# Row sums of the softmax inverted on GpSimd, one power of minus one for a pair of heads

### Which function is being tuned?

```python
def _mha(s, t, kv_w, q_w, o_w, o_b, mask):          # B=4, 256 rows, H=16, D=64
    k, v = jnp.split(s @ kv_w, 2, axis=-1)
    q = t @ q_w
    k, v, q = (_heads(k), _heads(v), _heads(q))
    scores = jnp.einsum('bhqd,bhkd->bhqk', q, k) * D ** (-0.5)
    scores = jnp.where(mask[:, None] == 0, -1e9, scores)
    attn = jax.nn.softmax(scores, axis=-1)
    o = jnp.einsum('bhqk,bhkd->bhqd', attn, v)
    ...
    return o @ o_w + o_b
def step(t, p):                                      # six times
    t = _mha(tn, tn, skv, sq, sow, sob, tgt_mask) + t        # tn = _ln(t, norm_g, norm_b)
    t = _mha(src, tn, ckv, cq, cow, cob, src_mask) + t
    t = t + (jax.nn.relu(tn @ w1 + b1) @ w2 + b2)            # tn = _ln(t, pg, pb)
```

### What does the change do?

The two reciprocals of a pair leave VectorE's program, in the layers and ahead of them. GpSimd waits until the exponentials of both heads are done, raises the four columns of sums (two heads, two row tiles) to the power of minus one in one instruction, waits for that, and then makes the four scalings. A tile of minus ones is set once at the start. The reciprocals of the three nets at the end stay on VectorE.

```diff
--- before.py
+++ after.py
@@ -316,6 +316,7 @@
         min_u = sb("min_u", [P, 4, RT])
         row_sum = sb("row_sum", [P, 4, RT])
         row_inv = sb("row_inv", [P, 4, RT])
+        minus_one = sb("minus_one", [P, 2, RT])
         bn = sb("bn", [P, B, RT, 6])
         mean_var = sb("mean_var", [P, B, RT, 2])
         var_eps = sb("var_eps", [P, B, RT])
@@ -377,7 +378,7 @@
         attw_loaded, mlp_loaded = sem("attw_loaded"), sem("mlp_loaded")
         ident_zeroed, ident_ready = sem("ident_zeroed"), sem("ident_ready")
         cw_zeroed, neg_ready, none_ready = sem("cw_zeroed"), sem("neg_ready"), sem("none_ready")
-        half_ready = sem("half_ready")
+        half_ready, one_ready = sem("half_ready"), sem("one_ready")
         scores_ready, turned_ready, att_ready, proj_ready = (
             sem("scores_ready"), sem("turned_ready"), sem("att_ready"), sem("proj_ready"))
         out_ready, out_taken = sem("out_ready"), sem("out_taken")
@@ -981,12 +982,6 @@
                         op0=ALU.add, op1=ALU.min, accum_out=min_u[:, slot, r:r + 1])
                 d.then_inc(shifted, 1)
 
-            def invert(seg, s, j):
-                slot = 2 * (s % 2) + j
-
-                dve.wait_ge(exp_done, seg.pair(s) * 2 + j + 1)
-                nc.vector.reciprocal(row_inv[:, slot, :], row_sum[:, slot, :]).then_inc(inv_ready, 1)
-
             def take_turned(seg, s):
 
                 dve.wait_ge(turned_ready, (seg.pair(s) + 1) * 2)
@@ -1179,9 +1174,6 @@
                     held = not (warm and s == STEPS)
                     asked = not (final and s >= STEPS - LEAD)
                     if first_of_two(s):
-                        if held:
-                            invert(seg, s, 0)
-                            invert(seg, s, 1)
                         if had:
                             take_turned(seg, s - 1)
                         shift(seg, s + 1, 0)
@@ -1191,10 +1183,8 @@
                         if asked:
                             take_q(seg, s + LEAD)
                         sum_up(seg, s)
-                        invert(seg, s + 1, 0)
                         rows_moments(seg, s)
                         rows_variance(seg, s)
-                        invert(seg, s + 1, 1)
                         if warm:
                             warm_up(s)
                     else:
@@ -1265,10 +1255,8 @@
             shift(seg, STEPS, 1)
             first_lo(6)
             take_q(seg, STEPS + 2, start_q[2])
-            invert(seg, STEPS, 0)
             first_lo(7)
             take_q(seg, STEPS + 3)
-            invert(seg, STEPS, 1)
             stats(1, 1)
             steps(seg)
             for l in range(LAYERS - 1):
@@ -1288,7 +1276,12 @@
             def scale_probs(seg, s, j):
 
                 slot = 2 * (s % 2) + j
-                pool.wait_ge(inv_ready, seg.pair(s) * 2 + j + 1)
+                if j == 0:
+                    heads = slice(slot, slot + 2)
+                    pool.wait_ge(exp_done, 2 * seg.pair(s) + 2)
+                    nc.gpsimd.tensor_tensor(row_inv[:, heads, :], row_sum[:, heads, :], minus_one[:, :, :], ALU.pow
+                                            ).then_inc(inv_ready, 1)
+                    pool.wait_ge(inv_ready, seg.pair(s) + 1)
                 for r in range(RT):
                     g = nc.gpsimd.tensor_scalar(probs[:, slot, r, :], probs[:, slot, r, :], row_inv[:, slot, r:r + 1],
                                                 1.0, ALU.mult, ALU.mult)
@@ -1436,6 +1429,8 @@
             pool.wait_ge(ident_zeroed, 1)
             nc.gpsimd.affine_select(out=ident[:, :], in_=ident[:, :], compare_op=ALU.not_equal, fill=1.0, base=0,
                                     pattern=[[-1, P]], channel_multiplier=1).then_inc(ident_ready, 1)
+            nc.gpsimd.memset(minus_one[:, :, :], -1.0).then_inc(one_ready, 1)
+            pool.wait_ge(one_ready, 1)
             for w in (cw_kT, cw_vT):
                 nc.gpsimd.memset(w, 0.0).then_inc(cw_zeroed, 1)
             nc.gpsimd.memset(neg_none[:, :], 0.0).then_inc(none_ready, 1)
```

### What does the profiler show before the change?

One profiled execution on the slowest core, in us unless ns is written; L12 is line 12 of the kernel. 1 busy time (PEld: TensorE's weight loads), 2 busy tenths in 40 slices (PEclk: granted clock), 3 DMA queues, 4 the chain that ended last, 5 costly groups with the idle time before them and its releaser, 6 DMA issues. The chain is left out here.

```text
span 1704.5 us, 51509 instructions
## 1 busy us (share of the span) xinstructions
PE 1640.0 (96%) x18680; PEld 1328.0 (78%) x18680; DVE 1360.4 (80%) x5447; ACT 1311.7 (77%) x4347; POOL 1000.0 (59%) x2083
## 2 busy tenths in 40 slices
PE   5999999999999999999999999999999999999976
PEld 4788787788777887777888777888778788877765
DVE  6988878888877888787888878888887888867735
ACT  5778887878887777887777888777887777877843
POOL 4556765556775556666555766555676555555522
PEclk9999999999999999999999999999999999999998
DMA  7100200100200010100010020010020000000000
GB/s 185 46 1 2 53 2 2 54 2 2 53 2 2 9 48 2 38 17 2 2 54 2 2 53 2 2 54 2 2 53 2 2 17 2 2 2 2 2 1 13
DMA packets 53770, 33.93 MB, mean 20 GB/s; under 512 B 21649, under 2 KB 50193, under 8 KB 53521
## 3 DMA queue, kind: packets, MB, share of 16 engines
q1 hardware_dynamic: 53520, 30.64, 6.7%
HBM read 30.11 MB, written 0.52 MB: 18 GB/s over the span
## 5 line engine op out<-in xcount | busy, mean ns | idle before, releaser
L1293 POOL TENSOR_SCALAR probs<-probs,row_inv 128x256 f32<-128x256 f32 x1536 | 708.7, 479 | 567.5 <-DVE row_inv L988 566.2
L813 ACT ACTIVATE probs<-scores,min_u 128x256 f32<-128x256 f32 x1536 | 711.9, 478 | 167.1 <-DVE min_u L978 166.5
L813 ACT ACTIVATION_READ_ACCUMULATOR probs<-scores,min_u 128x1 f32 x1536 | 323.3, 210 | 0.0
L978 DVE CUSTOM_DVE_ANT_0 scores<-scores,neg_self 128x256 f32<-128x256 f32 x768 | 302.1, 454 | 23.2 <-PE scores L508 17.7
L978 DVE CUSTOM_DVE_ANT_0 scores<-scores,neg_cross 128x256 f32<-128x256 f32 x768 | 302.1, 454 | 13.4 <-PE scores L508 10.3
L549 PEld LDWEIGHTS turned<-ident,probs 64*128 64x128 f32 x6144 | 225.0, 139 | 110.0 <-issue 84.8
L832 ACT ACTIVATE q_hi<-q_ps 128x512 fp32r<-128x512 f32 (+1 forms) x382 | 187.4, 490 | 126.9 <-PE q_ps L533 125.6
L549 PE MATMUL turned<-ident,probs 64*128 64x64 f32 x6144 | 274.9, 229 | 9.6 <-DVE v L1021 3.1
L993 DVE COPY probsT<-turned 128x512 f32<-128x512 f32 x384 | 261.6, 681 | 13.0 <-PE turned L549 12.3
L821 ACT ACTIVATE probsT<-turned 128x512 f32<-128x512 f32 x384 | 237.1, 617 | 27.3 <-PE turned L549 25.3
L999 DVE TENSOR_TENSOR q_lo<-q_ps,q_hi 128x512 fp32r<-128x512 f32 (+1 forms) x382 | 210.3, 551 | 56.6 <-ACT q_hi L832 55.4
(11 more groups left out here) (216 smaller groups left out, 3270.2 us busy)
## 6 DMA issues: line engine op xcount, KB each, us to landing
w_qkv<-in_sa_kv SPq DMA_DIRECT2D x12, 512.0 KB, 6.4
w_qkv<-in_sa_q SPq DMA_DIRECT2D x6, 512.0 KB, 4.9
w_o<-in_sa_ow SPq DMA_DIRECT2D x6, 512.0 KB, 4.0
cw<-in_ca_qT SPq DMA_DIRECT2D x6, 512.0 KB, 6.4
cw<-in_ca_ow SPq DMA_DIRECT2D x6, 512.0 KB, 7.0
cw<-in_ca_kvT SPq DMA_DIRECT2D x24, 128.0 KB, 4.5
w_up<-in_ff_w SPq DMA_DIRECT2D x6, 256.0 KB, 2.9
w_down<-in_ff_w SPq DMA_DIRECT2D x6, 256.0 KB, 3.2
```

The source lines that it names most:

```text
L813: e = nc.scalar.activation(probs[:, slot, r, :], scores[:, score_bank(s, j), r, :], ACT.Exp, bias=min_u[:, slot, r:r + 1], scale=-1.0, acc ...
L978: d = nc.vector.tensor_tensor_reduce(out=scores[:, score_bank(s, j), r, :], in0=scores[:, score_bank(s, j), r, :], in1=neg_cross[:, b, :] ...
L1293: g = nc.gpsimd.tensor_scalar(probs[:, slot, r, :], probs[:, slot, r, :], row_inv[:, slot, r:r + 1], 1.0, ALU.mult, ALU.mult)
```

### How long did it take before?

| | before |
|---|---|
| time, median of 3 runs (lowest to highest) | 1707.11 us (1706.67 to 1707.14) |
| time of the profiled execution | 1706.3 us |
| span of the profiled execution | 1704.5 us |
| TensorE matmuls, busy | 1640.0 us (96%) |
| VectorE, busy | 1360.4 us (80%) |
| ScalarE, busy | 1311.7 us (77%) |
| GpSimd, busy | 1000.0 us (59%) |
| mean granted TensorE clock | 0.993 of full speed |

### Did it help?

Slower: a run takes 4.6% more time than it did.

The kernel became slower: 1785.45 us as the median of four runs (1784.43 to 1786.91) against 1706.89 us, a ratio of 1.0461 with a 95% interval of 1.0446 to 1.0477.

A forecast was written before the change was run, and what follows sets the result against it. TensorE, busy 96% of the span, was taken to bound the kernel in the layers. Cross attention stalls of 17 us less some 4 us for the earlier VectorE gave +13 us: 1720 us, between 1699 and 1768.

The forecast's parts named there:

- the power in front of the scalings: Between exponentials and transposes, the power needs both heads' sums; scalings begin some 0.8 us later, against 0.46 us of slack.
- That the powers fit on GpSimd, "on average": On GpSimd over the whole span, 384 powers of 0.9 us add about 346 us, 1000 to 1346 of 1704.5, still fitting.
- The stall in cross attention: At TensorE's transposes of probabilities, half of 96 double steps stall: 48 x 0.35 = 17 us lost.
- Nothing in self attention: In self attention steps, queries and values give TensorE more work per pair, so no loss was counted.
- Little from VectorE: VectorE, 80% busy, loses 116.8 us of reciprocals; shifts and evictions start slightly sooner in some steps, gaining some 4 us.
- The rival of a faster kernel: Power near 0.70 us absorbed by slack, freed VectorE shortens TensorE's idle time: about 1698 us; chance of over 0.2% faster 0.22.

### Why was the prediction wrong?

The forecast was 1720 us, from 1699 to 1768; the kernel took 1785.45 us. The direction was right, and so was one of its reasons, the power in front of the scalings; the size was not, as another cost was put at nothing.

- **The main cause.** A power of 128x4 takes GpSimd 1.021 us, and it stands in front of every pair's scalings, in a stretch of each layer where GpSimd has hardly any time left. With a multiplication of the same shape and waits in its place (0.202 us), which leaves out the inversion, the kernel took 1712.72 us: 72.7 us of the loss of 78.6 us are the power's length.
- **That the powers fit on GpSimd, "on average": the step that failed.** The prediction summed GpSimd's load over the whole span, 1346 of 1704.5 us, and counted it at no cost. In steps 28 to 59 of a layer, with the splits of the next layer's weights, GpSimd had 86.72 of 125.03 us to do, and 32 powers make it 119.4 us, 95%, before any pause. There the second layer lost 13.16 us, in the 32 steps that follow only 1.20 us. Within the stretch some steps are overfull: in the fourth layer's steps 34 and 35 GpSimd's 6.27 us and two powers make 8.31, where the steps had taken 7.04 us. With the reciprocals left on VectorE and the powers added on GpSimd behind the scalings of their pair, the kernel still took 1741.36 us beside 1706.17 us: 35.2 us for a term that the prediction had set to nothing.
- **The stall in cross attention.** TensorE's wait for late probabilities was put at 0.35 us in half of the 96 double steps (two steps each), from one step's slack of 0.46 us and a power of 0.9 us, 17 us in all. The power was near its estimate (1.021 us), but in the fourth layer's 14 double steps of cross attention from step 32 to 59 the loss was 10.51 us (110.26 to 120.77), 0.75 us in the mean over all of them, as the delay and GpSimd's lateness add up: in a step of the third layer, where GpSimd came to the power 0.56 us late from its splits, TensorE stood 0.78 us for the first head's probabilities and 0.45 us for the second's. The last layer, with no next layer's weights to split, lost 3.88 us in the same steps (120.68 to 124.56), 0.28 us in the mean, much nearer to the forecast; other work that fills it differs too. The slack of one step without splits didn't stand for those with them.
- **Nothing in self attention.** Nearly so where GpSimd has no weights of the next layer to split: the 32 steps from step 60, mostly self attention, grew by 1.20 us in the second layer. But the last four steps of self attention, 28 to 31, in which such splits fall, grew by 2.49 us in the fourth layer (14.79 to 17.28).
- **Little from VectorE.** Some 4 us were allowed; with no inversion in the layers the kernel took 1702.59 us, 3.6 us less than the 1706.17 us beside it. So the 116.8 us of reciprocals that VectorE lost were nearly all hidden.
- **The rival of a faster kernel**, a power of hardly more than 0.70 us that the slack absorbs, fell with the power's 1.021 us. Another explanation, that the joint wait for both heads makes the loss, fell as its larger part: with the multiplication in the power's place, waiting for both heads and all, the kernel was within 10.1 us of the one without inversion. With a power for each head the kernel took 1794.93 us, slower and not faster than with one for both, though with 148.1 us more of powers on GpSimd.

What stays open is the exact share of the delay. The power costs 35.2 us where it stands behind the scalings; the rest is put down to the delay in front of them by subtraction, and no kernel here has that delay without the load. That the place counts by itself shows in the fourth layer's steps 36 to 39, where GpSimd has room for the powers (13.67 of 14.24 us): there they cost 0.22 us behind the scalings and 3.01 us in front of them, and a multiplication in front, with the same waits, cost 0.53 us.

### What carries over to other kernels?

Before work is moved to an engine with idle time, add it to that engine's load in each stage, not over the span: 59% became 78% on the whole, but 95% of the old length where the engine also had other work, over 100% in single steps of it, and there the time went. An instruction moved in front of a consumer on the same engine can be paid twice, as load and as delay; here that it freed an engine that was 80% busy and didn't set the pace gave back hardly anything. A run with a cheap operation of the same shape and waits in its place tells its length from its order.

### What did the runs show of the hardware?

On GpSimd the operation mattered more than the amount of data in such small instructions: 128x4 took 0.202 us as a multiplication and 1.021 us as a power, and a power of 128x2 0.703 us, so that two more columns cost 0.318 us. VectorE's reciprocal of 128x2 took 0.158 us. The scalings behind a power, which wait for its result, begin some 0.1 us after its end (748.45 + 1.01 = 749.46, scalings at 749.57); the next power, which waits for nothing on GpSimd, follows the scalings without a pause (749.57 + 1.85 = 751.42, power at 751.38).
